# Probabilities and quantised activations transposed by DMA instead of TensorE, in a fused attention and feed-forward kernel

### What is the reference?

```python
# x [64, 64, 256], ctx [64, 256, 256], float32
def xattn(x1, x2, Wq, Wkv, Wo, bo):            # 16 heads of 64
    q = x1 @ Wq
    k, v = jnp.split(x2 @ Wkv, 2, axis=-1)
    q, k, v = map(split_heads, (q, k, v))
    attn = softmax(einsum('bhid,bhjd->bhij', q, k) * 64 ** -0.5)
    return merge_heads(einsum('bhij,bhjd->bhid', attn, v)) @ Wo + bo
def attn(x, Wq, Wk, Wv, gamma, beta):          # 16 heads of 16
    q, k, v = (heads(x @ W.T) for W in (Wq, Wk, Wv))
    p = softmax(einsum('bqhd,bkhd->bhqk', q, k) * 256 ** -0.5 * dist_w)
    return layernorm(merge_heads(einsum('bhqk,bkhd->bqhd', p, v))) * gamma + beta
def ffn(x, w1, conv_w, conv_b, w2):            # hidden 1024
    h = silu(depthwise_conv1d(bit_linear(x, w1), conv_w, conv_b))
    return bit_linear(h, w2)                   # rows quantised to 8 bits, weights ternary
x = x + xattn(layernorm(x), ctx, ...)
x = x + attn(layernorm(x), ...)
x = x + ffn(layernorm(x), ...)
```

### What does the change do?

The probabilities are no longer transposed by TensorE in float32 and split after that. They are split first, in their own layout: ScalarE writes the high half (PH), GpSimd the low half (PL), into `prob`, and one transposing DMA from the SP queue (DT) turns both halves, 256 KB, into `pT`. `E` has four buffers, `prob` two, `pT` four. In the second attention AH, AL and AD do the same with 512 KB (AT is gone), and F5 is a transposing DMA of `nb` into `nT`. The statistics of the layer norms are joined by VectorE's bn_aggr, with three small steps left on GpSimd. The scaling of `E` becomes two tensor_scalar instructions. ORDER, and with it the places of the PSUM banks, is new.

```diff
+BANKED = ("S", "PV", "qp", "q", "lnT", "out", "y", "A2", "Aq", "Ak", "Av", "AS", "APV",
+          "F2", "F3", "F4", "F6", "WS")
+PAIRED = ("PV", "qp", "q", "lnT", "out", "A2", "Aq", "Ak", "Av", "F2")
...
+    ("S", 1), ("qp", 1, 1), ("PV", -1), ("F1",), ("CX", 3), ("qp", 1, 2), ("qp", 1, 3), ("X0",), ("LN", "F"),
+    ("q", 2), ("EX", 1), ("RC", 1), ("out", 3), ("PH", 0), ("PL", 0), ("F1a",), ("RB",), ("S", 2), ("EX", 2),
+    ("X1",), ("S", 3), ("EX", 3), ("F1b",), ("S", 4), ("PH", 1), ("PL", 1), ("DT", 0), ("q", 3), ("EX", 4),
+    ("RC", 2), ("y", 0), ("y", 1), ("RC", 3), ("qp", 2, 0), ("qp", 2, 1), ("RC", 4), ("LX", 0), ("LX", 1), ("F2",),
+    ("S", 5), ("A1",), ("PH", 2), ("PL", 2), ("qp", 2, 2), ("qp", 2, 3), ("LN", "A"), ("F3", 0), ("DT", 1),
+    ("F3", 1), ("EX", 5), ("PH", 3), ("A1a",), ("DT", 2), ("PL", 3), ("DT", 3), ("S", 6), ("PV", 0), ("PV", 1),
+    ("PH", 4), ("EX", 6), ("RC", 5), ("S", 7), ("RC", 6), ("A2",), ("F3b", 0), ("S", 8), ("F3b", 1), ("EX", 7),
+    ("F3", 2), ("PL", 4), ("DT", 4), ("PH", 5), ("PL", 5), ("DT", 5), ("Aq",), ("Ak",), ("EX", 8), ("LN", "X"),
+    ("Av",), ("RC", 7), ("RC", 8), ("F3", 3), ("PH", 6), ("qp", 3, 0), ("qp", 3, 1), ("PH", 7), ("PL", 6),
+    ("S", 9), ("PL", 7), ("PV", 2), ("PV", 3), ("PV", 4), ("qp", 3, 2), ("EX", 9), ("PV", 5), ("X1a",), ("RC", 9),
+    ("S", 10), ("AS", 0, 0), ("EX", 10), ("AS", 0, 1), ("F3b", 2), ("F3b", 3), ("qp", 3, 3), ("DT", 6), ("PV", 6),
+    ("lnT",), ("DT", 7), ("PH", 8), ("PL", 8), ("PV", 7), ("PH", 9), ("PL", 9), ("RC", 10), ("S", 11), ("S", 12),
+    ("AX", 0), ("AH", 0), ("EX", 11), ("AL", 0), ("EX", 12), ("DT", 8), ("F4", 0, 0), ("S", 13), ("PH", 10),
+    ("DT", 9), ("EX", 13), ("RC", 11), ("F4", 0, 1), ("PH", 11), ("PL", 10), ("PL", 11), ("S", 14), ("RC", 12),
+    ("F4b", 0), ("RC", 13), ("S", 15), ("AS", 1, 0), ("AD", 0), ("DT", 10), ("AS", 1, 1), ("F4c", 0), ("EX", 14),
+    ("EX", 15), ("out", 0), ("q", 4), ("F4", 1, 0), ("F4", 1, 1), ("DT", 11), ("PH", 12), ("AX", 1), ("PH", 13),
+    ("AH", 1), ("PL", 12), ("PL", 13), ("PV", 8), ("F5", 0), ("AL", 1), ("RC", 14), ("DT", 12), ("PV", 9),
+    ("DT", 13), ("PV", 10), ("XB",), ("APV", 0), ("F4b", 1), ("F4c", 1), ("out", 1), ("RC", 15), ("PH", 14),
+    ("PV", 11), ("AD", 1), ("PL", 14), ("qp", 4, 0), ("q", 5), ("F5", 1), ("qp", 4, 1), ("qp", 4, 2), ("PH", 15),
+    ("PL", 15), ("DT", 14), ("DT", 15), ("PV", 12), ("CX", 0), ("PV", 13), ("qp", 4, 3), ("CX", 1), ("APV", 1),
+    ("LX", 2), ("F6",), ("A7",), ("LN", "O"), ("S", 16), ("qp", 5, 0), ("EX", 16), ("RC", 16), ("A7a",),
+    ("out", 2), ("LX", 3), ("A7b",), ("PV", 14), ("CX", 2),
...
+        E = sb("E", [P, NE, 2, 2, P], F32)
+        nmax, den, rden = sb("nmax", [P, NE, 2], F32), sb("den", [P, NE, 2], F32), sb("rden", [P, NE, 2], F32)
+        prob = sb("prob", [P, NP, 2, 2, 2, P], F16)
+        pT = sb("pT", [P, NT, 2, 2, QH * S], F16)
...
+                    elif k == "DT":
+                        sp.wait_ge(p_low, 16 * i + (e[1] + 1))
+                        sp.sem_inc(sp_passed, 1)
+                        if it.key != 0 or e[1] >= NT:
+                            sp.wait_ge(full, it.pv_full(e[1] - NT))
+                            sp.sem_inc(sp_passed, 1)
+                        sp.dma_start_transpose(pT[:, e[1] % NT].rearrange("p h t (j q) -> p (h t j) q", j=2),
+                                               prob[:, e[1] % NP].rearrange("p h t j k -> p (h t j k)")).then_inc(pT_in[e[1] % NT], 16)
...
+                    elif k == "AD":
+                        t = e[1]
+                        sp.wait_ge(a_lo, 2 * i + (t - 1))
+                        sp.sem_inc(sp_passed, 1)
+                        if t == 1 or it.key > 1:
+                            sp.wait_ge(full, it.thru(n_full, ("APV", 0)) if t else it.thru_last(n_full, ("APV", 1)))
+                            sp.sem_inc(sp_passed, 1)
+                        sp.dma_start_transpose(p2[:].rearrange("p h j q -> p (h j) q"),
+                                               pa[:].rearrange("p h k -> p (h k)")).then_inc(p2_in[t], 16)
...
+                    elif k == "F5":
+
+                        sp.wait_ge(n_done, 2 * i + (e[1] - 3))
+                        sp.sem_inc(sp_passed, 1)
+                        if e[1] == 0:
+                            sp.wait_ge(full, it.before(n_full, -AFTER_F6[it.key]))
+                            sp.sem_inc(sp_passed, 1)
+                        sp.dma_start_transpose(nT[:, e[1]], nb[:].rearrange("p (k t) -> p k t", k=NM)).then_inc(nT_in[e[1]], 16)
...
+                z = stat[c]
+                pool.wait_ge(aggregated[c], n + 1)
+                pool.tensor_tensor(z["rstd"], z["mv"][:, :, 1], eps[:], ALU.add).then_inc(steps_of[c], 1)
+                pool.wait_ge(steps_of[c], 2 * n + 1)
+                pool.tensor_tensor(z["rstd"], z["rstd"], neghalf[:], ALU.pow).then_inc(steps_of[c], 1)
+                pool.wait_ge(steps_of[c], 2 * n + 2)
+                pool.sem_inc(pool_passed, 1)
+                for t in range(2):
+                    last = pool.tensor_scalar(z["nmr"][:, t:t + 1], z["mv"][:, t, 0:1], z["rstd"][:, t:t + 1], -1.0, ALU.mult, ALU.mult)
...
-                pool.tensor_tensor(E[:, slot], E[:, slot], rden[:, slot, :].unsqueeze(2).broadcast_to([P, 2, NK]),
-                                   ALU.mult).then_inc(scaled, 1)
+                pool.sem_inc(pool_passed, 1)
+                for j in range(2):
+                    last = pool.tensor_scalar(E[:, slot, :, j, :], E[:, slot, :, j, :], rden[:, slot, j:j + 1], 1.0, ALU.mult, ALU.mult)
+                last.then_inc(scaled, 1)
...
+                    elif k == "PL":
+                        pool.wait_ge(p_high, 16 * i + (e[1] + 1))
+                        flat = lambda t: t.rearrange("p t j k -> p (t j k)")
+                        pool.tensor_tensor(flat(prob[:, e[1] % NP, 1]), flat(E[:, e[1] % NE]), flat(prob[:, e[1] % NP, 0]),
+                                           ALU.subtract).then_inc(p_low, 1)
...
+                    elif k == "AL":
+                        pool.wait_ge(a_hi, 2 * i + (e[1] - 1))
+                        pool.tensor_tensor(pa[:, 1], W[:].rearrange("p h k -> p (h k)"), pa[:, 0], ALU.subtract).then_inc(a_lo, 1)
...
-                        act.activation(pT_hi[:, e[1] % 2], two(bank[:]), ACT.Copy).then_inc(hi_ready, 1)
+                    elif k == "PH":
+                        act.wait_ge(scaled, 16 * i + (e[1] + 1))
+                        if it.key > 0 or e[1] >= NP:
+                            act.wait_ge(*pT_landed(i, e[1] - NP))
+                        flat = lambda t: t.rearrange("p t j k -> p (t j k)")
...
-                        act.activation(p2_hi[:, 4 * e[2]:4 * e[2] + 4, :], bank[:].rearrange("p (h t) -> p h t", h=4), ACT.Copy).then_inc(hi_ready, 1)
+                    elif k == "AH":
+                        t = e[1]
+                        act.wait_ge(a_exp, 2 * i + (t - 1))
+                        if t == 1:
+                            act.wait_ge(p2_in[0], 16 * i)
+                        elif it.key > 1:
+                            act.wait_ge(p2_in[1], 16 * i - 16)
+                        act.activation(pa[:, 0], W[:].rearrange("p h k -> p (h k)"), ACT.Copy).then_inc(a_hi, 1)
...
+            def norm(c, n):
+
+                z = stat[c]
+                dve.wait_ge(st_ready[c], n + 1)
+                dve.sem_inc(dve_passed, 1)
+                for t in range(2):
+                    last = dve.bn_aggr(z["mv"][:, t, :], z["bn"][:, t, :])
+                last.then_inc(aggregated[c], 1)
...
-                    elif k == "T":
-                        low(pT_lo[:, e[1] % 2], two(bank[:]), pT_hi[:, e[1] % 2]).then_inc(moved_d, 1)
...
-                    elif k == "T":
-                        s = e[1]
-                        pe.wait_ge(scaled, 16 * i + (s + 1))
-                        for kt in range(2):
-                            for j in range(2):
-                                last = pe.transpose(bank[:, kt * 256 + j * P:kt * 256 + (j + 1) * P], E[:, s % 2, j, kt * P:(kt + 1) * P], ident[:])
...
-                        if e[1]:
-                            whole(("T", s))
-                        else:
-
-                            pe.wait_ge(moved_d, it.thru_last(n_moved_d, ("T", s)))
+                        pe.wait_ge(*pT_landed(i, e[1]))
...
-                    elif k == "AT":
-                        t, c = e[1:]
-                        if c == 0:
-                            pe.wait_ge(a_exp, 2 * i + (t - 1))
-                        for j in range(4):
-                            h = 2 * (4 * c + j)
-                            last = pe.transpose(bank[:, j * P:(j + 1) * P], W[:, h:h + 2, :].rearrange("p h k -> p (h k)"), ident[:])
...
-                    elif k == "F5":
-                        t = e[1]
-                        pe.wait_ge(n_done, 2 * i + (t - 3))
-                        bb = bank[:].bitcast(BF16)
-                        for j in range(NM):
```

(148 more changed lines are left out.)

38 lines of the change are left out of this document (13 added, 25 removed), and 38 rows, old and new, of tables (LAST, ORDER, WEIGHTS).

### What does the profiler show before the change?

How to read it: one execution, slowest core, us unless ns; L and a number is a source line. 1 busy time by engine, 2 the same in 40 slices (tenths; PEclk the granted TensorE clock), 3 DMA queues, 4 the chain that set the end, 5 groups by cost and what they waited for, 6 DMA issues and landing times.

```text
span 1620.9 us, 45468 instructions
## 1 busy us (share of the span) xinstructions
PE 1523.8 (94%) x16068; PEld 1318.5 (81%) x16068; DVE 1374.7 (85%) x2719; ACT 1195.2 (74%) x2684; POOL 703.5 (43%) x1134
## 2 busy tenths in 40 slices
PE   3889999999999999999999999999999999999843
PEld 2768788888988888888888888898888889888632
DVE  5768989898998989899898989889898989989564
ACT  4666677878777787878777787877778787877433
POOL 3224372734436272543636263453627354353320
PEclk9999999999999999999999999999999999999876
DMA  6221010101101010110102020110101011000000
GB/s 153 73 72 60 21 54 21 60 21 34 35 15 58 21 60 21 41 40 15 47 21 60 21 60 21 34 31 17 60 21 60 21 34 46 15 28 9 14 14 7
DMA packets 59696, 61.40 MB, mean 38 GB/s; under 512 B 5648, under 2 KB 56976, under 8 KB 59536
## 3 DMA queue, kind: packets, MB, share of 16 engines
q1 hardware_dynamic: 59536, 58.92, 12.5%
HBM read 50.51 MB, written 4.19 MB: 34 GB/s over the span
## 4 chain that ended last, share of the span: by engine, by line
PE 89%; DVE 5%; ACT 4%; POOL 2%; issue 1%; SPq 0%; DMA 0%; DVEq 0%; POOLq 0%; ACTq 0%
PE bank L911 53%; PE bank L981 7%; PE bank L956 7%; PE bank L1007 5%; PE bank L1079 3%; PE bank L1051 3%; PE bank L1097 2%; PE bank L1059 2%; PE bank L1086 2%; PE bank L1069 1%; PE bank L1040 1%; PE bank L1024 1%; PE bank L1092 1%; ACT E L617 1%; PE bank L934 0%
## 5 line engine op out<-in xcount | busy, mean ns | idle before, releaser
L503 POOL TENSOR_TENSOR E<-E,rden 128x512 f32<-128x512 f32 x256 | 265.8, 1041 | 560.5 <-DVE rden L717 560.3
L911 PE MATMUL bank<-pT_hi,c_hi 128*128 128x256 f16 x1024 | 279.7, 273 | 9.9 <-ACT E L617 8.2
L911 PE MATMUL bank<-c_hi,qp_hi 128*128 128x256 f16 x1024 | 281.2, 275 | 3.4 <-DVE qp_lo L696 3.2
L911 PE MATMUL bank<-c_lo,qp_hi 128*128 128x256 f16 x1024 | 281.2, 275 | 0.0
L911 PE MATMUL bank<-c_hi,qp_lo 128*128 128x256 f16 x1024 | 281.1, 275 | 0.0
L911 PE MATMUL bank<-pT_hi,c_lo 128*128 128x256 f16 x1024 | 279.4, 273 | 0.0
L911 PE MATMUL bank<-pT_lo,c_hi 128*128 128x256 f16 x1024 | 279.3, 273 | 0.0
L593 ACT ACTIVATE o_hi<-bank 128x512 f16<-128x512 f32 x256 | 153.4, 600 | 143.2 <-PE bank L911 141.1
L617 ACT ACTIVATE E<-bank,nmax 128x256 f32<-128x256 f32 x512 | 238.7, 481 | 15.7 <-DVE nmax L712 15.4
L590 ACT ACTIVATE pT_hi<-bank 128x512 f16<-128x512 f32 x256 | 152.9, 597 | 105.4 <-PE bank L981 105.3
L696 DVE TENSOR_TENSOR o_lo<-bank,o_hi 128x512 f16<-128x512 f32 x256 | 174.7, 687 | 36.5 <-ACT o_hi L593 33.5
(11 more groups left out here) (183 smaller groups left out, 4127.5 us busy)
## 6 DMA issues: line engine op xcount, KB each, us to landing
cst<-in_ctx_n SPq DMA_DIRECT2D x64, 256.0 KB, 2.8
cst<-in_ctx_t SPq DMA_DIRECT2D x64, 256.0 KB, 3.6
xin<-in_x SPq DMA_DIRECT2D x16, 256.0 KB, 3.4
x<-in_x SPq DMA_DIRECT2D x16, 256.0 KB, 3.2
kd<-k SPq DMA_DIRECT2D x128, 32.0 KB, 2.0
out_dram<-yo SPq DMA_DIRECT2D x16, 256.0 KB, 3.0
sT<-in_wq SPq DMA_DIRECT2D x4, 256.0 KB, 8.3
o_hi<-in_wkT SPq DMA_DIRECT2D x4, 256.0 KB, 5.9
```

The source lines that it names most:

```text
L503: pool.tensor_tensor(E[:, slot], E[:, slot], rden[:, slot, :].unsqueeze(2).broadcast_to([P, 2, NK]), ALU.mult).then_inc(scaled, 1)
L911: last = pe.matmul(o, a, b, start=(k == 0), stop=(k == n - 1))
```

### How fast was the old version?

| | before |
|---|---|
| median of 3 runs | 1619.7 us (1619.23 to 1621.31) |
| the profiled execution | 1622.69 us, span 1620.9 us |
| TensorE, matmuls | 1523.8 us busy (94%) |
| TensorE, weight loads | 1318.5 us (81%) |
| VectorE | 1374.7 us (85%) |
| ScalarE | 1195.2 us (74%) |
| GpSimd | 703.5 us (43%) |
| granted TensorE clock, mean | 0.975 |

### What did the forecast say?

The prediction took TensorE to bound the kernel: removing 155 us of transposes from its path leaves 1,465 us, and 25 us given back make 1,490 us, range 1,450 to 1,610.

### What happened to the run time?

New time over old: 0.9335, so faster.

The changed kernel takes 1511.3 us (median of 4, 1509.72 to 1514.38) against 1619.47 us, a ratio of 0.9335 with a 95% interval of 0.9316 to 0.9355.

What follows compares the result with a forecast made beforehand.

Steps and rivals of the forecast that it cites:

- The transposes cost 155 us on the path: TensorE's chain of waits: 256 x 0.44 + 32 x 0.87 + 32 x 0.45 = 155 us, all on the path.
- No other engine becomes the bound: VectorE, ScalarE and GpSimd: none becomes the bound at 1,465 us; VectorE loses evictions of 175 and 41 us.
- GpSimd takes 342 us more of low halves: GpSimd's low halves: 256 x 1.07 + 32 x 2.13 = 342 us added to 703, still under 1,465.
- The statistics, put down as a few microseconds: Layer-norm statistics on GpSimd: claimed to be a few microseconds.
- The queue keeps up: One DMA queue: 352 parts of 256 KB, one each 4.2 us of 1,465; expected to keep up.
- The prediction's way to a slower kernel: DMA queue: 5 us per 256 KB transposing DMA gives 1,760 us, about 1,800 with the ends; chance of slower 0.2.
- 25 us are given back, for new waits and in the last two passes: TensorE's waits for the queue, and last two passes growing where little covers the latency: together 25 us given back.

### Why was the prediction right, and which term was mis-sized?

The prediction was 1,490 us with a range of 1,450 to 1,610; the kernel took 1511.3 us, 108 us faster than before. The main cause of the gain is the one foretold: in the steady passes TensorE was busy without a gap, and the change takes 9.68 us of transposes per pass off it. A pass fell from 92.99 to 83.51 us. With four transposes per attention step put back on TensorE as idle work, 113 of the 155 us, and everything else of the change kept, the kernel took 1600.7 us and the pass 90.1 us.

- **The transposes cost 155 us on the path, by their share of the chain of waits.** Right in the steady passes, where 9.48 of 9.68 us per pass came back. The mean duration of a matmul in its group (277 ns) would have given twice and more; the distance between them in the chain of waits (0.44 us for four) was the right measure.
- **No other engine becomes the bound.** Right, but narrowly for VectorE. It was to lose the 216 us of its evictions (copies from PSUM to SBUF), and its busy time fell by 107. The aggregation of the statistics costs it 15 us, and some operations with all operands in SBUF grew by about 77 us (the last section has them; these are sums over groups, which overlap). It stands at 93 of 100 us mid-span. With 174 us of evictions put back on it the kernel took 1592.6 us and the pass 88.7: the relief of VectorE was needed as well.
- **GpSimd takes 342 us more of low halves.** They took 303 + 68 = 371 us, which it had room for (65% busy). The statistics, put down as a few microseconds, gave GpSimd back about 75 us: their groups add up to 169 us before and 95 after. At 43% and 65% busy it was not the bound, and no run shows what that is worth.
- **The queue keeps up.** Right. The SP queue's packets took 12.5% of 1620.9 us before and 48.1% of 1509.9 us after, so 352 transposing parts of 256 KB took (726.3 - 202.6) / 352 = 1.49 us each, against the 4.2 us there are. The prediction's way to a slower kernel, a queue that is held 5 us by each, was far off. Left out altogether, the transfers change the steady pass by 0.01 us.
- **25 us are given back, for new waits and in the last two passes.** This term was mis-sized: 44 us are given back. The end was the smaller place, with 9.5 us, and 32 us went in the first three passes (the time up to the first store of the output, in the third pass), which the prediction did not look at; 2.4 us went in the twelve steady ones. What they consist of: with the transposing DMAs left out, so that the products read constant tiles, the end gives 8.3 us, and the start 16.1 us (measured with the quantising of the weights spread, 306.3 to 290.2 us). That is 24 us for the transfers, the size put down for all. The quantising of the feed-forward weights, now in two lumps in the second pass, costs 5.6 us of start by the traces (the median fell by 3.9 us when it was spread). Some 10 us of start are left with neither. All of them are idle time of TensorE: it is busy 237.8 of these 290.2 us, and the start before, less its transposes, had 263.9 - 25.5 = 238.4 us of work. An evenly spread order for the first pass gives 5.4 us back where the transfers are kept, so the order is probably part of them, and the rest is open.

Why the start suffers is seen in the first attention's chain. Early on there is no second attention and no feed-forward to fill TensorE, so scores, exponentials, scaling, split, transfer and product stand one behind another, and a transfer right behind a weight load in the same queue took up to 7.0 us where the median is 3.1. The same 40 us before, after, and without the transfers and with the quantising spread (us, the five engines' busy time, clock, DMA share, GB/s):

```profile
60.00:80.00 20.00, 19.07 (x159) 16.61 (x158) 13.72 (x23) 13.08 (x31) 4.17 (x4) 0.91 0.17 54
80.00:100.00 20.00, 16.68 (x157) 13.72 (x154) 15.48 (x27) 13.34 (x33) 4.17 (x4) 1.00 0.22 66
```

```profile
60.00:80.00 20.00, 11.67 (x81) 8.67 (x80) 9.63 (x18) 11.11 (x29) 10.84 (x20) 0.75 0.52 122
80.00:100.00 20.00, 9.54 (x84) 8.24 (x83) 8.21 (x11) 10.07 (x21) 5.01 (x6) 0.84 0.35 79
```

```profile
60.00:80.00 20.00, 14.49 (x108) 11.49 (x106) 10.02 (x19) 11.75 (x29) 11.89 (x19) 0.83 0.17 54
80.00:100.00 20.00, 13.91 (x114) 11.71 (x113) 10.37 (x17) 12.66 (x34) 5.75 (x9) 0.83 0.14 40
```

TensorE's busy time is 35.8, 21.2 and 28.4 us of 40, so half of the fall is there without any transposing DMA; some 4 us of that are the 36 transposes of the old stretch themselves. Beside the idle time the granted clock is lower too: 0.75 and 0.84 as means of the two stretches, where 1.00 is 2.4 GHz and 0.5 is 1.2 GHz. Over the whole start it is 0.97 before, 0.90 after and 0.95 without the transfers and with the quantising spread, and the same matmuls kept TensorE busy 243.7 us after and 237.8 us in the last. So of what the transfers cost the start, some 10 us are idle time and some 6 us longer matmul time, which goes with the lower clock; no run holds the clock fixed.

The end is similar at smaller scale: in the last passes TensorE waited 14.4 us for two transfers of quantised rows, and 9.4 us where the transfer is left out. That is 5 of the 8.3 us.

### What carries over to other kernels?

Where an engine is busy without a gap, work taken off it can come back nearly in full (here 98% in the steady passes), provided that the next engine (here VectorE, at 89 of 100) is relieved by the same change; check both. Cost a moved operation by its distance in the chain of waits, not by its duration. And price a longer latency stage by stage: it was free in the steady passes, where other work fills in, and cost 24 us in the fill and the drain.

### What did the runs show of the hardware?

- **A transposing DMA was dearer than a plain one, though not slow.** The added 92.3 MB took 523.7 us of the 16 DMA engines' time, 176 GB/s; before, 58.9 MB of plain loads and stores took 202.6 us, 291 GB/s. The added packets are also smaller, about 250 bytes in the mean against 990, and no run separates the two. In issue, one of 256 KB held SyncE 1.23 us, a plain one of 256 KB mostly 0.38 to 0.47 us, and it landed 3.1 us after issue in the median (3.0 to 7.0). The Trainium skill ("Advanced Engine Details and Errata", X-Bar Transpose (TRN2)) says that transposing DMAs are as fast as regular ones on this chip; here they were not, and the measurement decides.
- **Some SBUF operations of VectorE became longer where a GpSimd operation runs beside them.** The copy `nb`, with source and destination in SBUF, took 690 ns in the median before and 1201 after, at most 2789. Its group and that of the product that writes `sT`, before and then after:

```profile
L823 DVE SCALAR_TENSOR_TENSOR sT<-th,cv 128x512 f32<-128x512 f32 x64 | 43.8, 684 | 9.1 <-ACT th L648 9.1
...
L846 DVE TENSOR_SCALAR nb<-nf 128x1024 bf16<-128x1024 f32 x32 | 24.0, 749 | 1.6 <-ACT nf L655 1.6
```

```profile
L891 DVE SCALAR_TENSOR_TENSOR sT<-sT,cv 128x512 f32<-128x512 f32 x64 | 77.8, 1234 | 0.2
L914 DVE TENSOR_SCALAR nb<-nf 128x1024 bf16<-128x1024 f32 x32 | 56.0, 1750 | 3.4 <-DMA nT<-nb 3.4
```

  One of the longest kind, in VectorE's and GpSimd's own timelines at one place:

```profile
458.66 1.84 POOL L552 TENSOR_SCALAR E<-E,rden 128x256 f32<-128x256 f32 x4
...
460.14 2.78 DVE L914 TENSOR_SCALAR nb<-nf 128x1024 bf16<-128x1024 f32 x1
460.46 1.90 POOL L584 TENSOR_TENSOR W<-W,nm 128x1024 f32<-128x1024 f32 x1
```

  The copy ends 0.56 us after the GpSimd operation that runs beside it. In sum `nb` grew by 32.0 us, the product that writes `sT` by 34.0 us, two scalings of `rows` by 11.1 us, while evictions from PSUM kept their 0.68 us, and so did a reduction of `W` from SBUF its 1.22 us. The transposing DMAs are not the cause: with them left out `nb` took 1208 ns in the median. In these traces it goes by which GpSimd operation runs beside it, and which of the two starts first. With the idle transposes put back on TensorE, which shifts the engines against each other, `nb` was down to 694 ns with as much GpSimd work as after. In that trace, at 484.21 us, it started 0.08 us ahead of a GpSimd addition (`x`), took 0.69 us itself, and the addition took 1.74 us instead of 1.27. The Trainium skill ("SBUF — State Buffer", Who interferes with whom) has VectorE's second port pair shared with GpSimd under an exclusive lock, and an operation with two SBUF inputs contend with a GpSimd instruction that reads SBUF. By that rule the traces agree: only operations with SBUF sources grew, and either engine's operation can be the one that is lengthened.
